# Early cross-attention projections one gap later, and the rows of maxima by two products and two transfers in a decoder layer

## The chip, the cores and the metric
One Trainium2 chip, one of its cores. The metric is the device time of one execution in microseconds (us); of the kernel before it was 285.5 us, the median of 3 runs (285.34 to 285.99). TensorE is called PE, VectorE DVE, ScalarE ACT, GpSimd POOL, and SyncE, which issues every DMA of this kernel, SP.

## The reference, cut to what matters
```python
# x, ctx: (16, 64, 256): 16 batches
x = layernorm(x + self_attention(x))                 # 16 heads of 16, over 64 tokens
x = layernorm(x + cross_attention(x, ctx))           # below
x = layernorm(x + ffn(x))                            # 8 routed experts (2 a token) + 1 shared

# cross attention: batch b, channels C = 64 (8 heads of 8), positions T = 256
q = rotary(Wq @ x[b] + bq);  k = rotary(Wk @ ctx[b] + bk);  v = Wv @ ctx[b] + bv
p = softmax(q_h.T @ k_h / sqrt(8))                   # 256 x 256 for each head h
out = Wo @ concat_h(p @ v_h.T) + bo
```
The layer treats the 64 tokens of a batch as the channels of the cross attention, so its scores are 8 heads of 256 by 256 for each of 16 batches.

## The kernel before
Tokens lie two batches (a *pair*, 128 rows) to a tile, so there are 8 pairs. The program is written by hand for each engine, with semaphores between them. Three stages follow one another and overlap at their edges.

**Self attention, by pairs.** `a_step(n)` on every engine carries four pairs at once: scores of pair n+1 (PE L1057), their maxima and subtraction (DVE L783, L788), exponentials (ACT L597), transposes (PE L1069), weighted values of pair n (PE L1107), their division (DVE L805, L807), and for pair n-2 the output product (PE L1084), the residual (DVE L798), the statistics (DVE L773, L776) and the normalisation (POOL L441 to L462). POOL also masks the keys of pair n+2 (L449).

**Early cross attention.** `all_steps` calls `a_step(i + 2)` and then `x_early(i)` for i = 0 to 4. The queries and keys of pairs 0 and 1 are made in these gaps: 16 products (PE L1154, `projection`), four multiplications with the rotary cosines and sines (DVE L823, `rotate`), the sum of the two parts (POOL L475, `rotated`), a rounded high part (ACT L619, `high_part`) and the rest as low part (POOL L479, `low_part`). When both parts of queries and keys are there, SP writes them to DRAM (L399) and reads them back spread over rows: four transfers into `qs` (`load_q`, L371 and L373) and six into `kmx` (`load_k`, L379).

**Cross attention, by batches.** `x_step(m)` has eight tiles. It makes the first scores of batch m+1 (PE L1249), of which DVE takes each head's negated row maxima (L834, `nmax`). At its tile 1 `maxima_rows(m)` turns the maxima of batch m from columns into rows by products with the identity (PE L1123) into PSUM; ACT copies them into `mrow` (L613, `evac_m`); SP moves them into four rows of `qs` (L384, `max_rows`). The second scores (PE L1261), which take queries, keys and these rows in one product, come out with the maximum already subtracted; ACT takes their exponentials (L633), PE the weighted values (L1135). The second scores of batch m begin at tile 6 of step m (`S2_AFTER` = 6), behind `wait_mrow`.

SP works in the order: for even m, the rows of batch m, then the DRAM copy of a later pair; for odd m, the rows of batch m, then the ten transfers of `load_q` and `load_k` of pair (m+3)/2. So the rows of batch m+1 stand behind these ten. They exist for m = -3 to 11.

The feed-forward stage after it is a long row of products on PE.

Of the kernel before, what the change touches and what calls it, by code (L numbers as in the profile page):

```python
# [46 lines left out]
def done(n):  # L47
    return n + 1
# [27 lines left out]
def build(nc, I, out):  # L76
# [8 lines left out]
    with ctx:  # L85
        def sb(name, shape, dt=F32):
            return ctx.enter_context(nc.sbuf_tensor("b_" + name, shape, dt))
# [38 lines left out]
        ident_r = sb("ident_r", [P, P], F32R)  # L126
        mrow = sb("mrow", [XH // 2, 2, 2, D], F32R)

# [128 lines left out]
        def wait_mrow(eng, b):  # L257

            eng.wait_ge(x_mrow[b % NSLOT], 16 * (b // NSLOT + 1))

# [68 lines left out]
        def _(sp):  # L329
# [27 lines left out]
            for e in range(2):  # L357
                sp.dma_start(kmx[59 + 4 * e:68 + 4 * e:8, :, :, e, :].rearrange("p s g q -> p (s g) q").bitcast(F32),
                             mrow[0:2, 0, 0, :].rearrange("p (o q) -> p o q", o=1).to_broadcast((2, 2 * NSLOT, D)).bitcast(F32)).then_inc(x_consts, 16)
            sp.wait_ge(zeroed, 2)  # L360
# [21 lines left out]
            def max_rows(b):  # L382
                sp.wait_ge(x_mte, done(b))
                sp.dma_start(qs[59:72:4, b % NSLOT].rearrange("p g q -> p (g q)").bitcast(F32),  # L384
                             mrow[:, b % 2].rearrange("p g q -> p (g q)").bitcast(F32)).then_inc(x_mrow[b % NSLOT], 16)

# [38 lines left out]
        def _(pool):  # L425
# [56 lines left out]
            def x_early(i):  # L482
                if i < 4:
                    rotated(i // 2, i % 2)
                if i:
                    low_part((i - 1) // 2, (i - 1) % 2)

# [87 lines left out]
        def _(sc):  # L575
# [32 lines left out]
            def evac_m(b):  # L608

                sc.wait_ge(x_mt, done(b))  # L610
                if b >= 2:
                    wait_mrow(sc, b - 2)
                a.copy(mrow[:, b % 2].rearrange("p g q -> p (g q)"), bank[0:XH // 2, b % 2, :]).then_inc(x_mte, 1)  # L613

# [6 lines left out]
            def x_early(i):  # L621
                if i:
                    high_part((i - 1) // 2, (i - 1) % 2)

# [136 lines left out]
        def _(ve):  # L761
# [6 lines left out]
            link(v.memset(wait_here[:], 1.0))  # L768
            v.tensor_copy(mrow[0:2, 0, 0, :], wait_here[0:2].to_broadcast((2, D)))
            v.memset(kmx[:].bitcast(F32), 0.0).then_inc(kmx_zero, 1)  # L770
# [43 lines left out]
            def x_early(i):  # L814
                if i in (0, 2):
                    rotate(i // 2, 0, 6)
                    rotate(i // 2, 1, 5)
# [206 lines left out]
        def _(pe):  # L1024
# [21 lines left out]
            def a_step(n, k):  # L1046
# [25 lines left out]
                if valid(k, n, -1, NPAIR):  # L1072
                    pe.wait_ge(a_on, done(n - 1))
                    wait_free(pe, a_ot, n - 1, 1)
                    if n in (3, 5):
                        pe.wait_ge(x_rope[1], done((n - 3) // 2))
                    for c in range(2):
                        last = nc.tensor.transpose(bank[:, 5, P * c:P * c + P], on[:, w, c].rearrange("p h d -> p (h d)"), K("ident"))
                    last.then_inc(a_t, 1)
# [31 lines left out]
            def maxima_rows(b):  # L1111
# [7 lines left out]
                else:  # L1119
                    pe.wait_ge(x_hlo, done(pair_of(b, b, -10)))  # L1120
                for gr in range(2):
                    for c in range(2):
                        last = mm(bank[0:XH // 2, b % 2, D * gr + P * c:D * gr + P * c + P], nmax[:, b % 2, c, 4 * gr:4 * gr + 4], ident_r[:],  # L1123
                                  start=True, stop=True, skip_group_check=True)
                last.then_inc(x_mt, 1)
# [13 lines left out]
            def x_early(i):  # L1139
                if i in (0, 2):  # L1140
                    n = i // 2
# [356 lines left out]
```

## Time and profile before
| what | value |
|---|---|
| median of the runs | 285.5 us |
| the profiled execution: its time, its span | 285.8 us, 284.0 us |
| granted clock of TensorE | 0.999 of full speed |
| PE busy | 271.9 us, 96% |
| DVE busy | 202.5 us, 71% |
| ACT busy | 156.4 us, 55% |
| POOL busy | 148.5 us, 52% |
| chain that ended last | PE 74%, DVE 7%, POOL 6%, issue 5%, ACT 3%, SP's queue 3%, DMA 1% |

The 1.8 us between time and span lie around the profiled instructions. Busy PE is a model of pipelined products, so small waits hide in its 96%; where another engine's wait or the chain names them, they are seen. The stages in the span: self attention to about 65 us, cross attention to about 200 us, feed-forward after it.

### The profile page before, as it was taken

The page shows a single profiled execution, that of the slowest core. Times are in us where ns is not written, and L with a number is a line of the kernel's source. Part 1 is how long each engine was busy: PE and PEld are TensorE (multiplying, and loading weights), DVE is VectorE, ACT ScalarE, POOL GpSimd, SP SyncE. Part 2 cuts the span into 40 slices and gives each one's busy share as a digit, 9 for nine tenths or more (in the row PEclk, how much of TensorE's full clock was granted, in tenths as well). Part 3 has the DMA queues.
Part 4 walks back from the last instruction along what each step waited for, and adds up shares of the span by engine and source line. Part 5 has one row for each costly group of instructions (what it writes and reads, how often), then busy time and mean ns, then how long its engine had stood idle before and what let it go on. Part 6 is the DMA issues. An engine that isn't in the chain of part 4 may idle for free.

```text
span 284.0 us, 6502 instructions
## 1 busy us (share of the span) xinstructions
PE 271.9 (96%) x2386; PEld 188.2 (66%) x2386; DVE 202.5 (71%) x443; ACT 156.4 (55%) x325; POOL 148.5 (52%) x238
## 2 busy tenths in 40 slices
PE   8999979999999999999999999999999999999991
PEld 7437867777665555555555545555778888888991
DVE  6646867866888797989988998553776464677454
ACT  1125837572458787879788777675634313232321
POOL 8069267763696464687868739501721193122004
PEclk9999999999999999999999999999999999999999
DMA  6992940144123242414132300000422004122102
GB/s 208 333 164 56 313 167 3 76 123 162 52 87 123 82 128 80 129 79 130 75 116 91 112 26 5 1 2 2 150 74 74 3 0 143 48 74 74 39 0 74
DMA packets 19618, 26.11 MB, mean 92 GB/s; under 512 B 3300, under 2 KB 13844, under 8 KB 19588
## 3 DMA queue, kind: packets, MB, share of 16 engines
q1 hardware_dynamic: 19588, 25.71, 28.7%
q8 instruction: 19, 0.31, 0.4%
q14 instruction: 11, 0.09, 0.1%
HBM read 20.11 MB, written 5.42 MB: 90 GB/s over the span
## 4 chain that ended last, share of the span: by engine, by line
PE 74%; DVE 7%; POOL 6%; issue 5%; ACT 3%; SPq 3%; DMA 1%; POOLq 0%; ACTq 0%; DVEq 0%
PE bank L1135 10%; PE bank L1307 8%; PE bank L1372 7%; PE bank L1249 7%; PE bank L1317 7%; PE bank L1261 6%; PE bank L1040 5%; PE bank L1107 3%; PE bank L1154 3%; PE bank L1057 2%; PE bank L1093 2%; PE bank L1069 2%; PE bank L1029 2%; PE bank L1200 2%; SPq L379 2%
## 5 line engine op out<-in xcount | busy, mean ns | idle before, releaser
L834 DVE TENSOR_REDUCE b_nmax<-bank 128x2 fp32r<-128x512 f32 x128 | 82.0, 684 | 14.2 <-PE bank L1249 13.6
L633 ACT ACTIVATE b_px<-bank 128x512 f32<-128x512 f32 x128 | 71.9, 595 | 27.6 <-PE bank L1261 26.8
L1261 PE MATMUL bank<-b_qs,b_kmx 64*128 64x256 f32 x256 | 51.2, 318 | 1.0 <-DMA b_qs<-b_mrow 0.6
L1249 PE MATMUL bank<-b_kmx,b_qs 64*128 64x512 f32 x128 | 48.3, 450 | 0.2
L1135 PE MATMUL bank<-b_px,b_vst 128*32 128x256 f32 x512 | 40.9, 391 | 0.0
L1261 PEld LDWEIGHTS bank<-b_qs,b_kmx 64*128 64x128 f32 x256 | 32.8, 185 | 6.9 <-ACT b_px L633 3.7
L1249 PEld LDWEIGHTS bank<-b_kmx,b_qs 64*128 64x128 f32 x128 | 23.0, 184 | 16.2 <-issue 7.7
L1372 PE MATMUL bank<-b_w_hi,b_kmx 128*128 128x256 f32 x144 | 26.7, 284 | 0.0
L718 ACT CAST b_kmx<-b_hilo 128x512 fp32r<-128x512 f32 (+1 forms) x20 | 11.5, 577 | 25.8 <-DVE b_hilo L911 25.8
L441 POOL TENSOR_TENSOR b_xst<-b_mv,b_half 128x1 f32<-128x1 f32 x16 | 3.4, 212 | 41.0 <-DVE b_mv L776 41.0
L1307 PE MATMUL bank<-b_hT,b_w_hi 128*128 128x512 f32 (+1 forms) x80 | 23.8, 381 | 0.0
L1317 PE MATMUL bank<-b_hT,b_w_hi 128*128 128x512 f32 (+1 forms) x80 | 23.5, 378 | 0.0
L1372 PEld LDWEIGHTS bank<-b_w_hi,b_kmx 128*128 128x128 f32 x144 | 22.6, 189 | 1.1 <-issue 0.2
L916 DVE TENSOR_TENSOR b_kmx<-b_hilo,b_kmx 128x512 fp32r<-128x512 f32 (+1 forms) x20 | 12.8, 638 | 12.4 <-ACT b_kmx L718 12.4
L449 POOL TENSOR_TENSOR a_km<-a_KT,b_con 128x512 f32<-128x512 f32 x16 | 16.2, 1039 | 7.8 <-DVE a_KT L811 7.5
L1372 PE MATMUL bank<-b_w_lo,b_kmx 128*128 128x256 f32 x72 | 20.2, 281 | 0.0
L903 DVE TENSOR_TENSOR b_hilo<-b_hilo,b_cx 128x512 f32<-128x512 f32 (+1 forms) x18 | 11.4, 631 | 12.4 <-ACT b_hilo L698 12.3
L441 POOL TENSOR_TENSOR b_frstd<-b_fmv,b_half 128x1 f32<-128x1 f32 x8 | 1.7, 218 | 34.7 <-DVE b_fmv L962 34.7
L698 ACT ACTIVATE b_hilo<-bank 128x512 f32<-128x512 f32 (+1 forms) x18 | 9.8, 547 | 14.6 <-PE bank L1307 14.5
L473 POOL TENSOR_TENSOR b_rope<-b_rope,b_con 128x512 f32<-128x512 f32 x6 | 7.6, 1275 | 17.7 <-ACT b_rope L661 17.7
L540 POOL TENSOR_TENSOR b_w_lo<-w_raw,b_w_hi 128x768 fp32r<-128x768 f32 x9 | 16.5, 1833 | 0.7
L1317 PEld LDWEIGHTS bank<-b_hT,b_w_hi 128*128 128x128 f32 x80 | 14.3, 190 | 3.3 <-issue 0.8
(149 smaller groups left out, 572.6 us busy)
## 6 DMA issues: line engine op xcount, KB each, us to landing
xscr<-b_hilo SPq DMA_DIRECT2D x8, 512.0 KB, 2.6
b_cx<-wrows SPq DMA_DIRECT2D x16, 256.0 KB, 3.2
b_qs<-xscr SPq DMA_DIRECT2D x24, 128.0 KB, 2.7
b_kmx<-xscr SPq DMA_DIRECT2D x48, 64.0 KB, 2.5
w_raw<-in_wgu SPq DMA_DIRECT2D x9, 256.0 KB, 4.1
w_raw<-in_wdn SPq DMA_DIRECT2D x9, 128.0 KB, 4.3
a_xT<-in_xT SPq DMA_DIRECT2D x2, 512.0 KB, 5.1
b_x<-in_x SPq DMA_DIRECT2D x1, 1024.0 KB, 11.0
```

Source lines behind the costliest of these rows:

```text
L449: g.tensor_tensor(km[:, n % 2, gr], KT[:, gr, (n + 2) * P:(n + 3) * P].rearrange("p (o t) -> p o t", o=1).to_broadcast((P, 4, P)), K("head ...
L540: g.tensor_tensor(w_lo[:, e], raw, w_hi[:, e].bitcast(F32), ALU.subtract).then_inc(f_wlo, 1)
L633: a.activation(px[:, tb // 4, S2_HEAD[tb % 4]].rearrange("p c q -> p (c q)"), bank[:, 5 + tb % 2, :], ACT.Exp, scale=float(XD) ** -0.5).th ...
L834: v.tensor_reduce(nmax[:, (k + 1) % 2, c, 4 * gr + 2 * hp:4 * gr + 2 * hp + 2], bank[:, s1_bank(8 * (m + 1) + t), :].rearrange("p (h k) -> ...
L916: v.tensor_tensor(act_r(i, 1)[:, 0:nt], act[:, i % 2, 0:nt], act_r(i, 0)[:, 0:nt].bitcast(F32), ALU.subtract).then_inc(f_alo, 1)
L1040: last = mm(bank[:, p0_bank(n), :], wqkv[:, w, c, P * gr:P * gr + P], xT[:, c, 512 * hf:512 * hf + 512], start=c == 0, stop=c == 1)
L1135: last = mm(bank[XROW * j:XROW * j + XROW, 7, 0:D], vst[:, n % 2, c, b % 2, at:at + XROW], px[:, gr, j, c, :], start=gr == 0 and c == 0, s ...
L1249: mm(bank[:, s1_bank(8 * b + t), :], qs[r, b % NSLOT, gr, P * c:P * c + P], kmx[r, b % NSLOT, gr].rearrange("p e k -> p (e k)"), start=Tru ...
L1261: last = mm(bank[:, 5 + tb % 2, D * c:D * c + D], kmx[r, s, gr, j % 2, P * c:P * c + P], qs[r, s, gr, :], start=True, stop=True, skip_grou ...
L1307: last = mm(bank[:, GATE, 0:nt], w[:, e, c * F:c * F + F], hT[:, hp, c, t], start=c == 0 and n == 0, stop=c == 1 and n == 2)
L1317: last = mm(bank[:, UP, 0:nt], w[:, e, (2 + c) * F:(2 + c) * F + F], hT[:, hp, c, t], start=c == 0 and n == 0, stop=c == 1 and n == 2)
L1372: last = mm(acc(tt), act_r(i, ap)[:, P * t:P * t + P], w[:, e, 4 * F:WE], start=ei == 0 and ACC[tt][1] == 0 and n == 0, stop=last_expert a ...
```

## The change
It has two parts.

First, in the gaps between the self-attention steps: the products and rotations of pair 0 go from gap 0 (after `a_step(2)`) to gap 1, those of pair 1 from gap 2 to gap 3. POOL's sums of queries and keys, before in two neighbouring gaps, are both in gaps 1 and 3; the high and low parts of both are in gaps 2 and 4. A guard on PE that protects a bank is moved along by one step.

Second, `maxima_rows` makes all eight heads' rows by two products of eight columns (one for each half of the positions) where it had four of four columns. So `mrow` has 8 rows of 256 instead of 4 rows of 512, ACT's copy is 8x256, and the move into `qs` is two DMAs of 4x256 instead of one of 4x512, both counted by the same semaphore, whose waits ask for 32 a batch instead of 16.

```diff
-        mrow = sb("mrow", [XH // 2, 2, 2, D], F32R)
+        mrow = sb("mrow", [XH, 2, D], F32R)
...
-            eng.wait_ge(x_mrow[b % NSLOT], 16 * (b // NSLOT + 1))
+            eng.wait_ge(x_mrow[b % NSLOT], 32 * (b // NSLOT + 1))
...
             def max_rows(b):
                 sp.wait_ge(x_mte, done(b))
-                sp.dma_start(qs[59:72:4, b % NSLOT].rearrange("p g q -> p (g q)").bitcast(F32),
-                             mrow[:, b % 2].rearrange("p g q -> p (g q)").bitcast(F32)).then_inc(x_mrow[b % NSLOT], 16)
+                for gr in range(2):
+                    sp.dma_start(qs[59:72:4, b % NSLOT, gr].bitcast(F32),
+                                 mrow[4 * gr:4 * gr + 4, b % 2].bitcast(F32)).then_inc(x_mrow[b % NSLOT], 16)
...
             def x_early(i):
-                if i < 4:
-                    rotated(i // 2, i % 2)
-                if i:
-                    low_part((i - 1) // 2, (i - 1) % 2)
+                for w in range(2):
+                    if i in (1, 3):
+                        rotated(i // 2, w)
+                    if i in (2, 4):
+                        low_part(i // 2 - 1, w)
...
-                a.copy(mrow[:, b % 2].rearrange("p g q -> p (g q)"), bank[0:XH // 2, b % 2, :]).then_inc(x_mte, 1)
+                a.copy(mrow[:, b % 2], bank[0:XH, b % 2, 0:D]).then_inc(x_mte, 1)
...
             def x_early(i):
-                if i:
-                    high_part((i - 1) // 2, (i - 1) % 2)
+                if i in (2, 4):
+                    high_part(i // 2 - 1, 0)
+                    high_part(i // 2 - 1, 1)
...
             def x_early(i):
-                if i in (0, 2):
+                if i in (1, 3):
                     rotate(i // 2, 0, 6)
                     rotate(i // 2, 1, 5)
...
-                    if n in (3, 5):
-                        pe.wait_ge(x_rope[1], done((n - 3) // 2))
+                    if n in (4, 6):
+                        pe.wait_ge(x_rope[1], done((n - 4) // 2))
...
-                for gr in range(2):
-                    for c in range(2):
-                        last = mm(bank[0:XH // 2, b % 2, D * gr + P * c:D * gr + P * c + P], nmax[:, b % 2, c, 4 * gr:4 * gr + 4], ident_r[:],
-                                  start=True, stop=True, skip_group_check=True)
+                for c in range(2):
+                    last = mm(bank[0:XH, b % 2, P * c:P * c + P], nmax[:, b % 2, c, :], ident_r[:],
+                              start=True, stop=True, skip_group_check=True)
...
             def x_early(i):
-                if i in (0, 2):
+                if i in (1, 3):
                     n = i // 2
                     pe.wait_ge(bo_ready, 1)
```

DVE's order before, from the end of `a_step(2)` (division of pair 2) into `a_step(3)`; line 823 is the rotation of pair 0:
```order
L805 RECIPROCAL a_rsum<-bank 128x16
L807 TENSOR_TENSOR a_on<-bank,a_rsum 128x8x2x16
L823 SCALAR_TENSOR_TENSOR b_rope<-bank,b_xbp,b_con 128x256 x4
L783 TENSOR_REDUCE a_amax<-bank 128x8 x2
L788 TENSOR_TENSOR a_prob<-bank,a_amax 128x2x256 x2
L798 TENSOR_TENSOR b_ysum<-bank,b_x 128x256
L773 BN_STATS b_stats<-b_ysum 128x6
```
The same stretch of the changed kernel and on to the next step:
```order
L808 RECIPROCAL a_rsum<-bank 128x16
L810 TENSOR_TENSOR a_on<-bank,a_rsum 128x8x2x16
L786 TENSOR_REDUCE a_amax<-bank 128x8 x2
L791 TENSOR_TENSOR a_prob<-bank,a_amax 128x2x256 x2
L801 TENSOR_TENSOR b_ysum<-bank,b_x 128x256
L776 BN_STATS b_stats<-b_ysum 128x6
L778 MEMSET b_wait_here 128x1
L779 BN_AGGR b_mv<-b_stats 128x2
L808 RECIPROCAL a_rsum<-bank 128x16
L810 TENSOR_TENSOR a_on<-bank,a_rsum 128x8x2x16
L826 SCALAR_TENSOR_TENSOR b_rope<-bank,b_xbp,b_con 128x256 x4
```
The four rotations have gone behind a whole step of self attention; PE's 16 projections that feed them went the same way.

SP's order before, from the rows of batch 1 to those of batch 3, with the ten loads of pair 2 between:
```order
L384 DMA b_qs<-b_mrow 4x512
L371 DMA b_qs<-xscr 32x4x256 x3
L373 DMA b_qs<-zrows 32x1024
L379 DMA b_kmx<-xscr 16x4x256 x6
L384 DMA b_qs<-b_mrow 4x512
L399 DMA xscr<-b_hilo 128x1024
L384 DMA b_qs<-b_mrow 4x512
```
The same of the changed kernel:
```order
L385 DMA b_qs<-b_mrow 4x256 x2
L371 DMA b_qs<-xscr 32x4x256 x3
L373 DMA b_qs<-zrows 32x1024
L379 DMA b_kmx<-xscr 16x4x256 x6
L385 DMA b_qs<-b_mrow 4x256 x2
L400 DMA xscr<-b_hilo 128x1024
L385 DMA b_qs<-b_mrow 4x256 x2
```
Between the copy of an odd batch's rows and the landing of the next batch's rows SP now has 14 issues where it had 12.

## Rows read from the trace of the kernel before
**Rows 1.** Timeline of PE (start us, us, engine, line, operation, names, count, idle before):
```profile
37.62 0.43 PE L1154 MATMUL bank<-b_x,b_xwp 64*64 64x256 f32 x2 [1.51 <-issue]
...
65.19 0.50 PE L1249 MATMUL bank<-b_kmx,b_qs 64*128 64x512 f32 x2
```
**Rows 2.** Timeline of DVE, ends of self-attention steps 2 to 5:
```profile
36.15 0.26 DVE L805 RECIPROCAL a_rsum<-bank 128x16 f32<-128x16 f32 x1 [0.63 <-PE bank L1107]
...
38.74 1.66 DVE L823 SCALAR_TENSOR_TENSOR b_rope<-bank,b_xbp,b_con 128x256 f32<-128x256 f32 x4 [1.88 <-PE bank L1154]
...
44.43 0.26 DVE L805 RECIPROCAL a_rsum<-bank 128x16 f32<-128x16 f32 x1 [0.63 <-PE bank L1107]
...
49.58 0.26 DVE L805 RECIPROCAL a_rsum<-bank 128x16 f32<-128x16 f32 x1 [0.63 <-PE bank L1107]
...
56.30 0.26 DVE L805 RECIPROCAL a_rsum<-bank 128x16 f32<-128x16 f32 x1 [0.63 <-PE bank L1107]
```
**Rows 3.** Timeline of POOL: normalised pairs 0 and 2, low part of pair 0's keys:
```profile
36.96 0.55 POOL L462 TENSOR_SCALAR b_x<-b_ysum,b_xst 128x256 f32<-128x256 f32 x1
...
50.49 0.56 POOL L462 TENSOR_SCALAR b_x<-b_ysum,b_xst 128x256 f32<-128x256 f32 x1
...
52.25 0.73 POOL L479 TENSOR_TENSOR b_hilo<-b_roped,b_hilo 128x256 fp32r<-128x256 f32 x1
```
**Rows 4.** Timeline of SP's queue: the last loads of pair 0:
```profile
58.35 4.69 SPq L379 DMA_DIRECT2D b_kmx<-xscr  x6
```
**Rows 5.** The page's part 6 (KB each, median us to landing):
```profile
b_kmx<-xscr SPq DMA_DIRECT2D x48, 64.0 KB, 2.5
```
**Rows 6.** Groups by line (busy us, mean ns of one, idle before):
```profile
L613 ACT CAST b_mrow<-bank 4x512 fp32r<-4x512 f32 x16 | 9.1, 570 | 1.7 <-PE bank L1123 1.7
...
L668 ACT COPY b_pvs<-bank 128x256 f32<-128x256 f32 x16 | 6.0, 377 | 0.9 <-PE bank L1135 0.9
...
L1123 PE MATMUL bank<-b_ident_r,b_nmax 128*4 128x128 f32 x64 | 6.6, 226 | 0.0
```
**Rows 7.** The chain that ended last, in order of time (start us, us, what):
```profile
96.00 0.33 PE bank L1123 x4
...
159.47 1.38 SPq L379
...
163.44 1.88 DMA b_qs<-b_mrow
```
**Rows 8.** Timeline of SP's queue in cross attention:
```profile
90.84 0.64 SPq L384 DMA_DIRECT2D b_qs<-b_mrow  x1
...
104.83 0.64 SPq L384 DMA_DIRECT2D b_qs<-b_mrow  x1
...
114.56 3.78 SPq L379 DMA_DIRECT2D b_kmx<-xscr  x6
...
148.69 0.64 SPq L384 DMA_DIRECT2D b_qs<-b_mrow  x1
```
**Rows 9.** Timeline of PE: first second-scores of batches 2, 4, 6, 10, 12 and 13:
```profile
93.22 0.61 PE L1261 MATMUL bank<-b_qs,b_kmx 64*128 64x256 f32 x3
...
107.42 0.61 PE L1261 MATMUL bank<-b_qs,b_kmx 64*128 64x256 f32 x3
...
121.72 0.51 PE L1261 MATMUL bank<-b_qs,b_kmx 64*128 64x256 f32 x2
...
151.04 0.50 PE L1261 MATMUL bank<-b_qs,b_kmx 64*128 64x256 f32 x2
...
165.36 0.51 PE L1261 MATMUL bank<-b_qs,b_kmx 64*128 64x256 f32 x4 [0.57 <-DMA b_qs<-b_mrow]
...
171.60 0.61 PE L1261 MATMUL bank<-b_qs,b_kmx 64*128 64x256 f32 x3
```
**Rows 10.** Timeline of ACT: the copy of batch 13's rows:
```profile
169.02 0.57 ACT L613 CAST b_mrow<-bank 4x512 fp32r<-4x512 f32 x1
```
**Rows 11.** Who waited for whom (us in total, times, longest us):
```profile
PEld bank L1261 <- ACT b_px L633: 3.7, 11, 0.4
```

More of the change, by code:

```diff
@@ L358, in _ @@
                 sp.dma_start(kmx[59 + 4 * e:68 + 4 * e:8, :, :, e, :].rearrange("p s g q -> p (s g) q").bitcast(F32),
-                             mrow[0:2, 0, 0, :].rearrange("p (o q) -> p o q", o=1).to_broadcast((2, 2 * NSLOT, D)).bitcast(F32)).then_inc(x_consts, 16)
+                             mrow[0:2, 0, :].rearrange("p (o q) -> p o q", o=1).to_broadcast((2, 2 * NSLOT, D)).bitcast(F32)).then_inc(x_consts, 16)
             sp.wait_ge(zeroed, 2)
@@ L768, in _ @@
             link(v.memset(wait_here[:], 1.0))
-            v.tensor_copy(mrow[0:2, 0, 0, :], wait_here[0:2].to_broadcast((2, D)))
+            v.tensor_copy(mrow[0:2, 0, :], wait_here[0:2].to_broadcast((2, D)))
             v.memset(kmx[:].bitcast(F32), 0.0).then_inc(kmx_zero, 1)
```

## The prediction, made before the changed kernel was run
> **What bounds the kernel now.** I read the table of busy time first, then the chain that ended last, and then the timelines of PE, DVE, ACT and SP's queue in the two stretches that the change touches. The chain is mostly PE, so what counts is where PE stands still, and which of those places the change fills or makes.
>
> In self attention the place is gap 0. PE stands 1.51 us before the first projection [rows 1]. The row names no releaser, but POOL's normalisation of pair 0 ends at 36.96 + 0.55 = 37.51 [rows 3], 0.11 before the projection's start at 37.62, and the projection takes that tile. DVE, whose next work is the rotation, stands for 1.88 [rows 2]. From one division to the next (line 805) DVE takes 44.43 - 36.15 = 8.28 us with this gap's rotation, 49.58 - 44.43 = 5.15 without one, and 56.30 - 49.58 = 6.72 with pair 1's rotation in gap 2, where no such wait stands [rows 2].
>
> In cross attention PE is nearly dense, and the question is what ends last before the second scores of a batch: PE's own row of work, or the arrival of the rows of maxima. For batch 12 it is the arrival: the transfer runs from 163.44 for 1.88 us [rows 7], and PE starts at 165.36 after a wait [rows 9]. The issue came late since SP was still busy with ten loads, one of which took 1.38 us to issue [rows 7]. For the other batches I compare SP's issue plus 1.88 with PE's start.
>
> **The early projections.** The same instructions run one gap later. At gap 1 pair 0 has been normalised for some 4 us, so the 1.51 us on PE and the 1.88 on DVE go. A gap with a rotation should then cost what gap 2 costs: 6.72 instead of 8.28, so **-1.56 us**. Pair 1's rotation keeps its price in its new gap. What could be late next is the first scores of batch 0, which need pair 0's ten loads. Before, the low part of its keys ended at 52.25 + 0.73 = 52.98 [rows 3], the last load's issue at 58.35 + 4.69 = 63.04 [rows 4], and its start some 0.6 earlier plus 2.5 [rows 5] gives 64.9 against PE's 65.19 [rows 1]: slack 0.3. After, both low parts follow the normalisation of pair 2, which ended at 51.05 [rows 3] and comes 1.56 earlier, at 49.5; two of 0.73 give 50.95, so the loads come 2.0 earlier while PE comes 1.56 earlier. The slack grows to 0.7 and the gain passes. Two sums in one gap (1.5 us on POOL) stand ahead of a key mask that PE wants a whole step later; I cost them, and the two casts on ACT, at nothing; if they delayed a step it would be by under 0.7 each, one sum's worth. Bounds of this part: -1.9 (all of DVE's wait) to 0 (the loads take its place).
>
> **The products of the maxima.** Four of them hold PE for 0.33 us [rows 7]; the group's mean of 226 ns is pipelined [rows 6]. Two fewer are 0.165 us a batch, 2.6 us over 16 if PE were the only bound. It isn't: PE waited 11 times for ACT before second scores [rows 11], mostly in the tile behind these products in even steps, where the exponentials decide. I count 0.165 where PE's row from the last odd batch is dense, once per pair of batches, and twice for batches 2 and 4, where the shorter copy helps ACT too. The copy becomes 8x256; the nearest row is a copy of 256 columns, 377 against 570 ns [rows 6], so 0.19 less; bounds 0 and 0.25.
>
> **The second transfer.** One issue of this kind takes 0.64 us on SP [rows 8]. Rows of 1 KB instead of 2 have no row of their own; issues of very different size take about the same (3.78 / 6 = 0.63 for 64 KB [rows 8]), so I take 0.64. As the wait is for both, the landing is later by at least that. Through the even batches' path it counts twice: the odd batch's second issue pushes the ten loads, and the even batch has its own. The Trainium skill (DMA: Bandwidth & Descriptors, HWDGE ordering) says that a transfer's completion lands only after every earlier write of the same DMA engine; here a load issued 0.64 before the rows' transfer takes 2.5 us to land [rows 5], so by that rule the first landing may be the load's, and the second adds less. By it 0.4 instead of 0.64 for the last issue, some 0.9 us less in all. No row separates the two.
>
> Landing against PE's start, before and after (2 x 0.64 - 0.19 = +1.09 on SP's path, less 0.165 where the products gate the copy):
> - Batch 2: 90.84 + 1.88 = 92.72 against 93.22 [rows 8, 9]. After: 92.72 + 0.925 = 93.64, so +0.42.
> - Batch 4: 104.83 + 1.88 = 106.71 against 107.42. After: 107.63, so +0.21.
> - Batches 6 and 8: SP was free at 114.56 + 3.78 = 118.34 [rows 8], landing from there 120.2; after 121.2 against 121.72 - 0.165 [rows 9]. No wait; batch 8 has the same pattern. -0.165 each.
> - Batch 10: 148.69 + 1.88 = 150.57 against 151.04; the copy is gated by ACT, so after 151.66: +0.62.
> - Batch 12: already waiting, so the whole +1.09. Batch 11's own small wait disappears in it.
> - Batch 13: the copy starts at 169.02 [rows 10], issue 0.60 later, landing 171.50 against 171.60 [rows 9]; after +0.64 - 0.19 gives 171.95: +0.35.
> - Batch 14: -0.165. Batches 0 and 15, and the odd ones to 9, whose slack is about 1 us: nothing more.
>
> Sum: 0.42 + 0.21 - 0.33 + 0.62 + 1.09 + 0.35 - 0.165 = **+2.2 us**. Low end: second landings that add 0.4, and no long issue ahead of batches 2, 4 and 10: the waits shrink to nothing except at 12 and 13, about -1.0. High end: 0.7 an issue and a long one (0.75) more ahead of batch 6 or 8: +3.4.
>
> **Forecast.** -1.56 + 2.2 = +0.64. On the profiled execution's 285.8 that is 286.4; the median before is 0.3 lower, so 286.1. All of cross attention and the feed-forward behind it should carry the shift.
>
> **Rivals.**
> 1. The waits don't come (faster). The even batches' rows still land before PE is there, because the second transfer overlaps the landing of the first and the loads. Then -1.56 stands and the products add up to -1.0: 285.5 - 2.1 = 283.4, and with one or two half waits 284.3. For it: at batches 2, 4 and 10 slack was 0.4 to 0.7. Against it: batch 12, where SP's path is already last. It decides where an added issue costs under 0.35.
> 2. The first part gains nothing (slower). The loads of pair 0, or POOL's doubled work, hold the first scores at 65.19: 285.5 + 2.2 = 287.7. For it: the slack there was only 0.3. Against it: the low parts come 2 us earlier.
> 3. The two cancel: half of SP's waits, all of the first part: 285.5 - 1.56 + 1.1 = 285.0.
>
> **How the numbers follow.** A measurement of this kernel can tell 0.2% (0.57 us) from no change, so faster is below 284.9 and slower above 286.1. Forecast 0.58: half a long issue either way puts it from 285.4 to 286.9, slower 0.36, same 0.22. Rival 1 0.20: faster 0.18, same 0.02. Rival 2 0.09: slower. Rival 3 0.13: same 0.09, faster 0.04. Sum: faster 0.22, same 0.33, slower 0.45. As cases of both signs count, the range for 8 in 10 is 284.3 to 287.3; the forecast's own is 285.4 to 286.9.
>
> **What would show it.** Right: no idle time of PE before its first projection; DVE's divisions 5.15 and 6.72 apart in steps 3 and 4; the first scores at 63.6; waits of PE for the rows' transfer at batches 2, 4, 10, 12 and 13, of about 0.7, 0.5, 0.8, 2.3 and 0.5 us; SP issuing without a break from the rows of batch 11 to those of 12. Wrong: first scores still near 65.2; no wait for the rows except at batch 12; a second row's issue clearly shorter than 0.64, or its landing less than 0.4 after the first.

## The result, and the profile after

The changed kernel took **283.99 us** (median of 7 executions, 283.43 to 284.61) against 285.50 (7, 285.02 to 285.99): a ratio of 0.9937, 95% interval 0.9922 to 0.9953, so 1.3 to 2.2 us **faster** (the medians are 1.5 apart). The prediction was 286.1 with a range from 284.3: the sign was wrong, and the time lies below the range. It lies inside what rival 1 gave (283.4 to 284.3). Two later comparisons, of 12 executions each, gave 285.08 (ratio 0.999, interval 0.9958 to 1.0022) and 286.47 (0.9984, 0.9939 to 1.0028). Neither shows a gain. The experiments explain the gain and most of why it isn't always there.

The first part did what it was said to do. PE's timeline of the changed kernel in gap 1 and at the first scores (start us, us, engine, line, operation, tiles, shapes, count), which answers [rows 1]:

```profile
39.55 1.13 PE L1110 MATMUL bank<-a_vbd,a_pT 128*64 128x34 f32 x32
40.61 0.43 PE L1156 MATMUL bank<-b_x,b_xwp 64*64 64x256 f32 x2
...
63.04 0.49 PE L1251 MATMUL bank<-b_kmx,b_qs 64*128 64x512 f32 x2
```

No idle time stands ahead of the first projection, and the first scores are at 63.04 instead of 65.19. DVE's divisions, answering [rows 2], stand 5.15 and 6.71 apart where 8.28 was:

```profile
35.57 0.26 DVE L808 RECIPROCAL a_rsum<-bank 128x16 f32<-128x16 f32 x1 [0.63 <-PE bank L1110]
40.72 0.26 DVE L808 RECIPROCAL a_rsum<-bank 128x16 f32<-128x16 f32 x1 [0.63 <-PE bank L1110]
47.43 0.26 DVE L808 RECIPROCAL a_rsum<-bank 128x16 f32<-128x16 f32 x1 [0.63 <-PE bank L1110]
```

Of the 2.15 us at the first scores, 0.58 were there before the change begins to act (36.15 against 35.57; this start varies from 35.38 to 36.69 between the profiles of kernels with the same warm-up) and 1.57 came from the gap.

The second part cost next to nothing in this execution. From the first scores to the products of the maxima of batches 12, 13 and 15 it took 95.09, 103.00 and 116.05 us before, and 95.19, 103.11 and 116.19 now. Five waits for rows were forecast. The view of waits has these for the products and for their weight loads (engine, line, what it waited for: us, times, longest):

```profile
PE bank L1263 <- DMA b_qs<-b_mrow: 0.6, 1, 0.6
PEld bank L1263 <- DMA b_qs<-b_mrow: 1.6, 4, 1.0
```

The one of the products is batch 12's, 0.65, and before it had been 0.57 [rows 9]. The weight loads wait there too, and for 0.23, 0.22 and 0.17 at batches 2, 11 and 13. SP's queue ahead of batch 12, now:

```profile
153.00 1.22 SPq L385 DMA_DIRECT2D b_qs<-b_mrow  x2
154.32 1.97 SPq L371 DMA_DIRECT2D b_qs<-xscr  x3
156.32 0.60 SPq L373 DMA_DIRECT2D b_qs<-zrows  x1
156.97 3.79 SPq L379 DMA_DIRECT2D b_kmx<-xscr  x6
160.80 1.32 SPq L385 DMA_DIRECT2D b_qs<-b_mrow  x2
```

The doubled issues are there at their price (1.22 and 1.32 for 0.64), but the six loads took 3.79. The same group in the kernel before, ahead of batches 10 and 12, each with one long issue in it (1.38 in the second [rows 7]):

```profile
144.07 4.57 SPq L379 DMA_DIRECT2D b_kmx<-xscr  x6
158.82 4.57 SPq L379 DMA_DIRECT2D b_kmx<-xscr  x6
```

That ahead of batch 10 now takes 3.78. Ahead of batch 2 the three loads into `qs` were long before, and are less so now (before, then after; without a long issue they take 1.97):

```profile
83.41 2.56 SPq L371 DMA_DIRECT2D b_qs<-xscr  x3
81.68 2.25 SPq L371 DMA_DIRECT2D b_qs<-xscr  x3
```

Ahead of batch 4 they went from 2.60 to 2.20. Why the long issues went or shrank is the first question. ACT's copy takes 357 ns (570 before [rows 6]), 0.02 us less than assumed.

### The profile page after: what moved, and what is told of

Read it like the earlier page. It is cut to its first block, busy times and chain, and to the rows that moved or that the text cites. A ratio compares the mean times of both kernels' runs of the same rounds, so it can differ in the third digit from the quotient of the medians.

```text
span 282.0 us, 6454 instructions
## 1 busy us (share of the span) xinstructions
PE 271.0 (96%) x2354; PEld 185.6 (66%) x2354; DVE 202.3 (72%) x443; ACT 153.2 (54%) x325; POOL 148.9 (53%) x238
## 4 chain that ended last, share of the span: by engine, by line
PE 74%; DVE 7%; POOL 6%; issue 5%; ACT 3%; SPq 3%; DMA 1%; POOLq 0%; ACTq 0%; DVEq 0%
PE bank L1137 9%; PE bank L1309 8%; PE bank L1374 7%; PE bank L1251 7%; PE bank L1319 7%; PE bank L1263 6%; PE bank L1043 5%; PE bank L1110 3%; PE bank L1156 3%; PE bank L1096 2%; PE bank L1060 2%; PE bank L1072 2%; PE bank L1202 2%; PE bank L1032 2%; PE bank L1087 2%
## 5 line engine op out<-in xcount | busy, mean ns | idle before, releaser
L1263 PE MATMUL bank<-b_qs,b_kmx 64*128 64x256 f32 x256 | 50.5, 319 | 1.1 <-DMA b_qs<-b_mrow 0.6
L1263 PEld LDWEIGHTS bank<-b_qs,b_kmx 64*128 64x128 f32 x256 | 32.0, 184 | 8.1 <-ACT b_px L636 4.5
L1137 PEld LDWEIGHTS bank<-b_px,b_vst 128*32 128x32 f32 x512 | 10.1, 108 | 9.8 <-issue 1.6
```

The source lines that it names most:

```text
L1137: last = mm(bank[XROW * j:XROW * j + XROW, 7, 0:D], vst[:, n % 2, c, b % 2, at:at + XROW], px[:, gr, j, c, :], start=gr == 0 and c == 0, s ...
L1263: last = mm(bank[:, 5 + tb % 2, D * c:D * c + D], kmx[r, s, gr, j % 2, P * c:P * c + P], qs[r, s, gr, :], start=True, stop=True, skip_grou ...
```

## The experiments

All line numbers shift by a few between kernels. A "load group" is SP's six loads into `b_kmx` of a pair; groups 3, 4, 7 and 8 stand ahead of batches 2, 4, 10 and 12.

### Each part alone
`e1` has the new gaps and the old rows, `e2` the old gaps and the new rows: in e1 the lines of `mrow`, `wait_mrow`, `max_rows`, `evac_m` and `maxima_rows` are as before, in e2 the five `x_early` functions' lines and PE's guard.

> Only the first part of the change: the projections and splits of pairs 0 and 1 moved by one gap; four products and one transfer for the rows of maxima as before. Theory (the gaps give the whole gain, the second part is worth about nothing): 1.5 to 1.6 us faster than before, 283.9; DVE's divisions of self-attention steps 3 and 4 are 5.15 and 6.72 us apart, the first scores of batch 0 come 1.57 us earlier relative to the division of pair 2. Rival (the second part gives a good share): 0.8 to 1.2 us faster only.

> Only the second part: two products of eight columns, a copy of 8x256 and two transfers of 4x256 a batch; projections in their old gaps. Theory (what PE and ACT save is given back in waits for the later rows): within 0.3 us of before. My old sum: 2.2 us slower. Rival (the products pay and the second transfer is hidden): 0.5 to 1.5 us faster. In the trace, from the first scores of batch 0 to the second scores of batch 12, theory 100.0 to 100.4 us against 100.17 before; old sum 101.9.

Measured: e1 284.27 us (12 executions, ratio 0.9954, 0.9925 to 0.9983), e2 286.4 (12, 1.0029, 0.999 to 1.0068). From the first scores to the second scores of batch 12 e2 took 99.81 us, where 100.0 to 100.4 was expected. The first part carries the gain: its interval lies below 1, that of the second part doesn't. In e1's trace the load groups 3, 7 and 8 took 4.14, 4.70 and 4.35; in e2's all eight took 3.77 to 3.79. So in these profiles the long issues of groups 7 and 8 go with the second part. Group 3 is another matter. All its issues are of ordinary length, and the extra 0.4 is a pause of 0.45 us between two of them. It stands ahead of SP's 76th transfer in every profile of this case, inside the group where the rows are one transfer and just ahead of it where they are two, so it costs the same in both.

### Two transfers without the two products
```diff
-                sp.dma_start(qs[59:72:4, b % NSLOT].rearrange("p g q -> p (g q)").bitcast(F32),
-                             mrow[:, b % 2].rearrange("p g q -> p (g q)").bitcast(F32)).then_inc(x_mrow[b % NSLOT], 16)
+                for gr in range(2):
+                    sp.dma_start(qs[59:72:4, b % NSLOT, gr].bitcast(F32),
+                                 mrow[:, b % 2, gr].bitcast(F32)).then_inc(x_mrow[b % NSLOT], 16)
```


> The kernel before with its four products and its copy of 4x512, but the rows moved by two transfers of 4x256 on SP, waited for together. It takes what the second part saves out and leaves its cost. Theory (each added issue costs SP some 0.64 us, and that comes out at the even batches where SP is last): 1.0 to 2.0 us slower than before, with waits of PE for the rows at batches 2, 10 and 12. Rival (the second transfer is hidden): within 0.3 us of before.

Measured: 289.14 us (6 executions, 1.0118, 1.0077 to 1.016). From the first scores to the maxima of batch 12 it took 97.1 and to batch 15 118.15: 2.0 and 2.1 more than before. So the second transfer has a real price where it comes alone; groups 7 and 8 were still long (4.41, 4.36). That it is near the prediction's +2.2 is chance: that sum had a shorter copy and fewer products in it, and the same list of landings without them gives about 4.0, an estimate from the rows of the prediction (0.78, 0.57, 0.81, 1.28 and 0.54 at batches 2, 4, 10, 12 and 13). The executions as wholes are some 3.4 us slower, more than the trace shows; three of the six had a mean clock of 0.987 to 0.990, of which more below.

### Are the long issues chance?


> The kernel before once more, unchanged, for its trace. Theory (long issues of 1.2 to 1.4 us on SP fall on other transfers in another execution): the load groups ahead of batches 10 and 12 take 3.8 us for their six issues and not 4.57, the wait at batch 12 is 0.1 to 0.3 us instead of 0.9, and a long issue stands somewhere else. Rival (they belong to a place in the program): the same groups are long again, 4.57 us, and the wait at batch 12 is 0.9 again.

Measured: 286.88 us, one execution of the kernel before. Groups 3, 7 and 8 took 4.15 (by the same pause), 4.75 and 4.83: long at the same places. It points to something fixed in the program. The part of the profile on DMA queues, taken in narrow windows, names it. In the kernel before, from 159.2 to 159.8 us (queue, kind: packets, MB, share of the 16 engines):

```profile
q8 instruction: 1, 0.02, 9.8%
```

A packet of instructions arrives on queue q8 every 11 to 14 us here, and in this window it meets the issue of 1.38 us that starts at 159.47 [rows 7]; another came at 146.1, in the long group of batch 10, and those at 83.7 and 98.1 stand at the long loads into `qs` ahead of batches 2 and 4. In the changed kernel they came at 146.6 and 161.4, both 0.6 us behind the end of the group (145.98 and 160.76). Counted from the first scores, the packet near batch 10 moved from 80.9 to 83.5 us and the next from 94.3 to 98.4. Two products and two weight loads fewer a batch are fewer instructions for PE, so each later packet is needed later.

Three things in the traces bear this out. When the packet near batch 10 comes, PE has started 2872 products and weight loads in the kernel before, 2881 in e1 and 2883 in the changed kernel: the same place in its program. From 50 us on, 70 issues of SP in the 18 profiles took over 0.70 us; all are loads from the scratch in DRAM, and for 69 of them a packet starts between 1.0 us before the issue and 0.2 behind its start. And the rows themselves, which come from SBUF, were never lengthened: 448 issues of 0.58 to 0.70 us, 13 of them with a packet from 0.3 before to 0.2 behind their start, where 23 of 25 loads into `b_kmx` were long. So the packet at 161.4, which falls into the rows' issue, costs the changed kernel no issue time, and in e2 one came at 161.5, 0.41 into the last load of group 8, and nothing was lengthened either.

### Moving the packets without touching the work
Both kernels add instructions to PE's warm-up alone, the first to the gaps-only kernel, the second to the whole change; beside them ran both kernels as they are.
```diff
-            for _ in range(11):
-                last = mm(bank[:, 7, 0:P], xwo[:], xwo[:], start=True, stop=True)
+            for _ in range(31):
+                last = mm(bank[:, 7, 0:44], xwo[:], xwo[:, 0:44], start=True, stop=True)
```
(and 24 products of 60 columns in the whole change)

> The first part alone once more. Expected near 0.995 of the kernel before. Its trace should repeat SP's long issues at the same places as its first profile (the third group of loads at 4.1, the seventh at 4.7, the eighth at 4.35), because they stand where an instruction-fetch transfer of queue q8 falls into them (those were at 82.0, 96.0, 144.4, 158.0). If the long issues were chance, they move or vanish.

> The first part alone, with 31 unused products of 44 columns in PE's warm-up in place of 11 of 128, so 80 more instructions in PE's stream at about the same warm-up time, and nothing changed behind it. Theory (q8 carries PE's instruction stream, one transfer per some 256 instructions, and such a transfer lengthens the SP issues that it falls into): every q8 transfer of the stretch with the attention comes about 4 us earlier (80/256 of their spacing of 12.3), so near 140 and 154 in place of 144.4 and 158.0; both then lie outside SP's seventh and eighth group of loads, which take 3.78 in place of 4.7 and 4.35, and the wait for the rows of batch 12 (0.41) is gone. Worth 0.3 to 0.6 us of the time. Rival (the long issues have to do with the work around them, not with the fetches): the same groups stay long whatever the fetches do.

> The whole change, with 24 unused products of 60 columns in the warm-up in place of 11 of 128 (52 more instructions). Theory: the q8 transfers at 146.4 and 161.2 come 2.5 us earlier, near 143.9 and 158.7, back into SP's seventh and eighth group of loads (142.2 to 146.0 and 157.0 to 160.8); these take 4.4 to 4.6 again in place of 3.78, and the wait for the rows of batch 12 grows from 0.65 to some 1.3, so 0.5 to 0.9 us slower than the changed kernel: it would then give the cost that the prediction expected, in part. Rival: no change of the loads, same time as the changed kernel.

> The changed kernel once more, on the same chip as the three that follow, so that the parts can be set against the whole. Theory (the second part costs nothing as long as SP's long issues go with it): about 0.994 of the kernel before, and 0.1 to 0.2% under the one with the gaps alone. Rival (the second part still costs the 1 us that it costs alone): the one with the gaps alone is faster than this by 0.3% or more. In the trace: all eight groups of SP's six loads into b_kmx at 3.78, the wait for rows at batch 12 near 0.65.

Measured: f2 283.52 (5 executions, 0.9933), f3 293.99 (5, 1.0292), f4 293.83 (5, 1.0286), f1 285.08 (12, 0.999). The expectation that the warm-up would take as long was wrong: a product record there takes 0.22 us at 44 or 60 columns and 0.20 at 128 (13.46 / 62, 10.49 / 48, 4.32 / 22), so the first scores came at 74.34 and 71.01 instead of 63.1. Part of that is the clock: the first 24 products behind the warm-up took 13.31 us in f3 and 10.54 in f2, and the profile's record of the granted clock, at its upper level, begins at 19.8 us in f3 and 16.1 in f4, where it begins at 4 to 7 us in the others. The times as wholes say nothing, then, but the order inside the cross attention does. SP's load groups of f2 (gaps only), those of batches 10 and 12 (its third group took 4.15 again, by the pause and not by a packet):

```profile
141.95 4.78 SPq L379 DMA_DIRECT2D b_kmx<-xscr  x6
156.71 4.06 SPq L379 DMA_DIRECT2D b_kmx<-xscr  x6
```
and of f3 (the same with 80 more instructions), the groups of batches 8, 10 and 12:
```profile
138.05 4.66 SPq L379 DMA_DIRECT2D b_kmx<-xscr  x6
153.89 3.79 SPq L379 DMA_DIRECT2D b_kmx<-xscr  x6
...
167.98 3.79 SPq L379 DMA_DIRECT2D b_kmx<-xscr  x6
```
f3's packets came at 126.6, 138.9, 151.0 and 163.2. The first two fall into the groups of batches 6 (123.72, now 4.42) and 8 (4.66), which had been 3.78 and 3.79; 151.0 falls into the four loads of `qs` ahead of batch 10's group, three of which took 2.64 instead of 1.97; batches 10 and 12 are free. Relative to the first scores, the packet near batch 10 moved from 80.7 to 76.7, 4.0 earlier, where 4 was expected, and it comes after 2880 products and weight loads as before. No wait for rows is left in f3, and from the first scores to batch 15 it took 115.28, where f2 took 115.51 and e1 115.85: 0.2 to 0.6 less, where 0.3 to 0.6 was expected. In f4 the packets at 151.9 and 164.4, counted from the first scores 2.7 and 5.0 earlier than in the changed kernel, hit groups 7 (4.10) and 8 (4.47), which are 3.78 and 3.79 there, and PE's wait for the rows of batch 12 grew to 1.89. **Shown: where a load of SP is long, a packet of instructions has met it, and where that happens follows from the count of PE's instructions and not from the work around it.** In f3 and f4 the difference is some products in the warm-up, 100 us earlier. To batch 15 f4 took 118.90, 2.7 more than the changed kernel, where 0.5 to 0.9 was expected; the rest is the subject of the next section.

### Why the changed kernel isn't always faster
f1 had 12 executions from 283.95 to 287.30, the gaps-only kernel beside it (f2) 5 and none above 283.98. Each run lists the mean granted clock of TensorE: the executions of f1 over 286 us had 0.985 to 0.991, the others 0.994 to 0.998. A second direct comparison:

> The first part alone, on the same chip as the two above and the changed kernel below: 283.5 to 284.3, with the long issues of SP once more in its third, seventh and eighth group of loads.

> The changed kernel on the same chip, to settle what the second part costs on top of the first. Theory: in the executions at a mean clock of 0.993 and more it is within 0.3% of the first part alone (283.99 and 284.38 against 284.26 and 283.52 so far); what costs is a second group of executions at a mean clock of 0.985 to 0.991 that takes 2 to 3 us more, which the two-transfer kernels fall into more often (13 of 37 so far, without counting the padded one) than those with one transfer (5 of 57). If the second part were a plain cost, the executions at full clock would differ by 1 us.

Measured: g3 284.19 (12 executions, 0.9933), g4 286.47 (12, 0.9984). Sorted by the mean clock (0.992 is the line), over all comparisons:

| kernel | executions at 0.992 or less | median of the others, in each comparison |
|---|---|---|
| before | 9 of 93 | 285.5, 285.5, 285.6, 285.7, 285.8 |
| first part alone | 2 of 29 | 284.3, 283.5, 284.0 |
| the change | 12 of 31 | 284.0, 284.4, 284.0 |
| second part alone | 5 of 12 | 285.8 |

At full clock, in the two comparisons that had both, the whole change was 0.9 us slower than its first part once and equal to it once. What the second part costs lies in the other executions, 1 to 4 us each. To see one, the changed kernel was profiled twice more:

> The changed kernel, for its trace in an execution at a mean clock under 0.992, should it fall into one (12 of 31 did). Theory: such a trace has one or two waits of PE for rows of over 1 us, and the granted clock falls to its lower level in the microseconds behind one of them; it costs 2 to 3 us. Rival: the clock falls where PE has not been idle.

> The same look at the changed kernel once more: a wait of PE for rows of over 1 us, and the lower granted clock right behind it, if the execution is one of those under 0.992; otherwise waits of at most 0.65 us and no stretch at the lower clock.

Both were of that kind: 287.53 us at 0.982, and 286.32 at 0.990. Of h3, SP's queue at batch 12, PE's wait there, and then busy time in stretches of 2 us (the columns: us; busy time and count of PE, PEld, DVE, ACT, POOL; the granted clock; the share of the DMA engines; GB/s):

```profile
157.53 4.41 SPq L379 DMA_DIRECT2D b_kmx<-xscr  x6
161.99 1.32 SPq L385 DMA_DIRECT2D b_qs<-b_mrow  x2
```
```profile
164.89 0.51 PE L1263 MATMUL bank<-b_qs,b_kmx 64*128 64x256 f32 x4 [1.65 <-DMA b_qs<-b_mrow]
```
```profile
161.00:163.00 2.00, 2.00 (x19) 1.06 (x17) 1.79 (x4) 1.30 (x3) 0.00 (x0) 1.00 0.31 76
163.00:165.00 2.00, 0.35 (x3) 0.12 (x3) 1.15 (x3) 0.06 (x1) 0.00 (x0) 1.00 0.09 31
165.00:167.00 2.00, 2.00 (x17) 0.98 (x19) 1.20 (x4) 1.09 (x2) 0.02 (x1) 0.76 0.00 0
167.00:169.00 2.00, 2.00 (x15) 0.97 (x16) 1.40 (x3) 1.36 (x3) 1.66 (x6) 0.50 0.00 0
169.00:171.00 2.00, 2.00 (x17) 1.16 (x16) 1.15 (x3) 1.53 (x5) 1.92 (x6) 0.50 0.00 1
171.00:173.00 2.00, 2.00 (x22) 1.13 (x14) 1.13 (x3) 0.93 (x3) 1.85 (x3) 0.54 0.01 3
```

The packet of instructions came between 160.6 and 161.2, inside the group this time; the group is 0.62 longer than in the first profile, the wait grew from 0.65 to 1.65, and behind this wait the clock is at its lower level (0.50, 1.2 GHz) for 6.8 us. To the maxima of batch 15 it took 119.16 from the first scores, 3.0 more than the 116.19 of the first profile: 1.0 in the wait and 2 at the lower clock. h4 is the same: group 4.72, packet at 160.5, wait 1.86, clock 0.66 from 165 to 170 us (3.4 us at the lower level). f4 too: wait 1.89, then 6.8 us at the lower level, 0.50 from 175 to 180 us. In the profiles whose wait at batch 12 was 0.41 to 0.86 the clock never left its upper level there. Of two waits of about 1.3 us in the next experiments, one was followed by the lower clock and one not. That the wait brings the lower clock is the order of events in four traces; no run held everything else fixed. In all profiles the clock is also lower in the last 0.5 to 3.8 us of the span, which alone brings the mean down to 0.993 at the lowest. The line of 0.992 isn't exact, as g1 below was profiled at 0.993 with 3.4 us at the lower level in the middle.

Between the five profiles of the changed kernel a few tenths decide. Counted from the first scores the packet near batch 12 came at 98.4, 98.3, 97.1, 97.0 and 97.3 us (first profile, f1, g4, h3, h4). In g4 it fell 0.44 behind the start of the last load and the group took 3.78; in h4 0.15 behind it, in h3 0.08 before it, and the group was long. So the change didn't remove the long issue of batch 12. It moved the packet to the edge of the group, where the issue is long in some executions and not in others.

### The rows ahead of the last two loads
From here on SP's order is changed. The last two of the six loads go behind the next rows, part 1 of `load_k` being these two and part 0 the first four:
```diff
                 if valid(k, m, 0):
                     max_rows(m)
+                if k % 2 == 0 and valid(k, m, 2):
+                    load_k(pair_of(m, k, 2), 1)
...
-                    load_k(n)
+                    load_k(n, 0)
```


> The whole change, and on SP the last two of a pair's six loads into b_kmx stand behind the rows of the next batch instead of ahead of them. Theory (what the second part costs is that the rows of an even batch wait behind ten issues): the rows of batch 12 leave 1.2 us earlier, the waits of 0.2, 0.2, 0.65 and 0.2 us for rows go, and with them PE's idle time that stood ahead of the stretch at the lower clock; no execution has a mean clock under 0.992 (5 of 12 of the changed kernel had, at 2.4 us more). Median 283.2 to 283.6. Rival (the two loads are then late for the first scores of the next pair, which PE begins some 2 us after they land by the changed kernel's trace): a wait of 0.5 us or more ahead of L1251 at batches 4, 6, 10, 12 or 14, and no gain.

> The first part alone with the same move of two loads behind the next rows, which here are one transfer. Theory: the wait of 0.4 us at batch 12 that the first part alone had in one of its two profiles goes; median 283.1 to 283.6, so at most 0.4 us under the first part alone, and about as fast as the whole change with this order. Rival: the pair's last loads come late, as above.

Measured: g1 287.27 (12 executions, 1.0021), g2 284.52 (12, 0.9953). It failed, by the rival that was named. PE's waits in g1:

```profile
PE bank L1253 <- DMA b_kmx<-xscr: 3.9, 5, 1.3
```
The first of them, of 1.32 us, ends at 79.77. The waits of the products for rows are gone (two of the weight loads, of 0.3, are left), and waits for loads stand in their place. In 80 to 84 us the granted clock was 0.59; 9 of g1's 12 executions are at 0.992 or less. The wait of the same place in g2 was 1.27 with the clock at 1.00 behind it. So the last loads are needed as soon as the rows.

### Four loads in SP's idle time
SP stands idle for 5.2 us between a pair's copy to DRAM and the rows of batch 11 (147.8 to 153.0 in the changed kernel). From batch 3 on, `load_q` goes there:
```diff
+                if k % 2 and m >= 3 and valid(k, m, 3):
+                    n = pair_of(m, k, 3)
+                    sp.wait_ge(x_scr, 16 * (n + 1))
+                    wait_free(sp, x_s2, 16 * n + 15, 48)
+                    load_q(n)
                 if valid(k, m, 0):
                     max_rows(m)
```


> The whole change, and from the pair of batch 6 on SP issues a pair's four transfers into b_qs (2.57 us) ahead of the rows of the odd batch, in the 4 to 5 us in which SP has nothing to do, instead of behind them. Nothing is deferred; the rows of the even batch stand behind six issues instead of ten. Theory (the second part costs by PE's idle time for rows, which at times brings the lower clock with it): rows of batches 4 to 12 leave up to 2 us earlier, no wait of PE for rows is left at 12, the executions at a mean clock under 0.992 (12 of 31 of the changed kernel) go or become rare, and the median is 283.1 to 283.8. Rival (the transfers into b_qs cannot start earlier, because the slots are freed or the scratch lands too late, and then hold up the odd rows): waits for rows at the odd batches 5, 7, 9, 11 of 0.5 us or more, and 285 or above.

> The same move of the four transfers with the first part alone (four products, one transfer of rows). Theory: the wait for rows at batch 12 (0.4 to 0.9 us in two of three profiles of the first part alone) goes; 283.0 to 283.7, so up to 0.9 us under the first part alone, and at most 0.3 us from the whole change with this order.

Measured: **h1 282.99 us** (6 executions, 282.66 to 283.48; ratio 0.9898, 0.9875 to 0.9921), h2 283.38 (6, 0.9907, 0.9883 to 0.9932). None of the 12 executions is at 0.992 or less, and in neither trace do the products wait for rows (in h1 the weight loads do three times, 0.28 us at most). SP's queue of h1 at the same place:

```profile
149.50 1.97 SPq L371 DMA_DIRECT2D b_qs<-xscr  x3
151.51 0.60 SPq L373 DMA_DIRECT2D b_qs<-zrows  x1
152.59 1.31 SPq L385 DMA_DIRECT2D b_qs<-b_mrow  x2
153.94 3.79 SPq L379 DMA_DIRECT2D b_kmx<-xscr  x6
158.83 1.32 SPq L385 DMA_DIRECT2D b_qs<-b_mrow  x2
```

The rows of batch 12 leave at 158.83 instead of 160.80, and SP waits for them, not they for SP: the loads end 1.1 us earlier, room enough for a long issue, though none fell there in this trace. With the path free the second part may have a gain of its own, 282.99 against 283.38 and 114.94 against 115.14 us from first scores to batch 15, but six executions each, whose ranges overlap, and one trace each don't show it. h1 is the fastest kernel of this study, 1.0 us under the change at full clock and 2.8 under before.

## Why the prediction was wrong, point by point

- **The first part: right.** -1.56 was forecast for the gap, -1.57 came (8.28 to 6.71 on DVE). The loads of pair 0 kept their distance, as argued, so rival 2 fell. First scores were forecast at 63.6 and came at 63.04; the 0.58 is the different start.
- **An issue more costs what an issue costs: right.** 1.22 to 1.32 for a pair of issues against 0.64, ACT's copy 357 ns. The landing too: by the semaphore's counts in the trace the first transfer of batch 12's rows is complete at 162.64 and the second at 163.25, 0.61 later, and 0.61 to 0.69 in the six batches looked at. From the first issue, at 160.80, to PE's start it is 2.50, where the sum had 1.88 + 0.64.
- **The landings: the step that failed.** The list of landings was made from SP's issue times of before, and so took over its long issues as if they were part of the work. They stood ahead of every batch for which it found a wait but the last: 2.56 and 2.60 us for the three loads into `qs` ahead of batches 2 and 4 (1.97 undisturbed), 4.57 for the six into `kmx` ahead of 10 and 12 (3.78). They came from the meeting of SP's loads with packets of PE's instructions, which the removal of four PE instructions a batch (two products, two weight loads) moved; in the first profile of the changed kernel 2.25, 2.20, 3.78 and 3.79 were left. At batch 12, from the rows of batch 11 on, SP's path with the landing is 1.16 longer and 0.79 shorter, and it begins 0.28 earlier: so the term +1.09 became +0.09 (second scores 100.17 us behind the first scores before, 100.26 now). The table has, for each batch, how much later its second scores begin, counted from the first scores: the prediction's terms added up, and three profiles of the same changed kernel.

| batch | forecast | first profile | g4 | h3 |
|---|---|---|---|---|
| 2 | +0.42 | +0.24 | -0.07 | +0.08 |
| 4 | +0.63 | +0.06 | -0.43 | +0.07 |
| 8 | +0.30 | -0.09 | -0.55 | -0.08 |
| 10 | +0.92 | -0.09 | -0.56 | -0.10 |
| 12 | +2.01 | +0.08 | -0.42 | +1.08 |
| 13 | +2.36 | +0.25 | -0.26 | +3.20 |
| 15 | +2.20 | +0.12 | -0.35 | +3.11 |

  In g4 no packet lengthens a load between the first scores and batch 4, and there the fewer products gain half a microsecond. In h3 the long issue of batch 12 is back, and behind the longer wait comes the lower clock. The low end of the range did leave out one long issue ahead of batches 2, 4 and 10, but kept batch 12's, which mattered most.
- **Rival 1** (the waits don't come) was right in the number, 283.4 to 284.3, and had 0.20. That was luck twice over. Its reason, that the second transfer overlaps the first and costs under 0.35, is not what happened: the issues cost 0.6 each, and the room came from elsewhere. And its 283.4 takes 0.5 off for the products where its words say up to 1.0, which would give 282.9.
- **The 0.4 for the last issue.** The rule of the Trainium skill that was weighed (DMA: Bandwidth & Descriptors, HWDGE ordering) is that a completion lands only after every earlier write of the same DMA engine. The 0.4 that the prediction drew from it has no row of its own, and the trace has 0.61. The last landing among the ten loads came at 163.62 and the rows' at 163.25, so here the rows didn't wait for all the loads; which DMA engines they share isn't shown, so this doesn't test the rule itself.
- **The lower clock: not in the prediction at all.** It had the wait of batch 12 at 2.3 us as a plain cost. A wait of 1.65 us cost a further 2. A cost of the forecast's size, 1 to 4 us, came in 12 of 31 executions, in another form.
- That 0 of the first 7 executions fell into it and 12 of the 24 later ones is not explained, and on it hangs whether the change is measured as faster. That the first comparison shows a gain is therefore in part chance. It may be how the chips differ; the runs don't settle it.

## What to carry to other kernels

Before a wait is priced from a queue's issue times, look at what made single issues of it long: a group that takes 4.57 us where its siblings take 3.78 holds something foreign, which an unrelated edit can move in or out, and which can also sit at an edge and come in some executions only. One profile of each kernel doesn't show that; five of the changed kernel did. A wait of the engine that bounds is not worth its length alone: here a wait that grew from 0.65 to 1.65 cost 3.0, with 6.8 us at half the clock behind it. And look for idle time of the queue ahead of what it does late: four transfers moved into 5 us of nothing gave more than the change under study did in cross attention, while deferring two that were wanted soon lost 0.8 us against the changed kernel of the same comparison (287.27 to 286.47), and 2.2 at full clock (286.2 to 284.0).

## What the runs showed of the hardware that was not expected

- A packet on the instruction queue q8 (0.02 MB), whose place follows the count of PE's instructions (2872 to 2885 products and weight loads ahead of the same packet, in five traces of four kernels), came every 11 to 15 us in the changed kernel's cross attention. Where it met SP's loads from DRAM, one issue took up to 1.9 us instead of 0.60 to 0.66, and the group of batch 10 or 12 0.3 to 1.0 more. SP's transfers from SBUF into `qs` weren't lengthened by it (0.58 to 0.70 in all 448). Counted from the first scores, the packet near batch 12 came at 97.0 to 98.4 us in five profiles of one kernel, which is enough to bring a group of SP in or out of reach.
- SP stopped for 0.45 us ahead of its 76th transfer in all 18 profiles.
- A second transfer of rows, issued 0.6 to 0.7 us behind the first, landed 0.61 to 0.69 us behind it in the six batches looked at.
- The granted clock went to its lower level right behind waits of PE of 1.65, 1.86 and 1.89 us in a stretch that was otherwise dense, for 6.8, 3.4 and 6.8 us, and for 3.4 us behind one of two waits of 1.3 us.
- Unused products in the warm-up took 0.20 us a record with 128 columns (f2) and 0.22 with 60 and 44 (f4, f3). In f3 and f4 the record of the upper clock begins 9 us and more later, so the width and the clock are not told apart.
